# The first batches of a fused attention and FP4 feed-forward layer: the order of the fill changed on four engines

### Which function is being tuned?

```python
g = x @ Wg.T + bg;  v = x @ Wv.T + bv                 # 16 heads of 8
dot  = einsum('bhid,bhjd->bhij', g, g)
corr = dot / (|g_i| * |g_j| + 1e-08) * m              # m: causal window of 128
corr = (corr + 1) / 2
denom = mean(corr, axis=3) + 0.5
fitness = 1 / (denom * sum(1 / denom, axis=2))
attn = softmax(corr * fitness[..., None] * m + (1 - m) * NEG)
x = layernorm(x + (attn @ v) @ Wo.T + bo)

def fp4(x):                                           # blocks of 16 along the last axis
    scale = max(max|xb| / 6, 1e-12)
    return GRID[searchsorted(MID, |xb / scale|)] * sign(xb) * scale
h = silu(fp4(x) @ fp4(w_gate).T) * (fp4(x) @ fp4(w_up).T)
out = layernorm(x + fp4(h) @ fp4(w_down).T)
```

### Which lines change?

- The pads of value slots 2 to 4, cleared before with one memset on GpSimd in step -2, are cleared one slot at a time in steps -1, 0 and 1, with a semaphore of their own that the first use of each slot waits for.
- Batch 0's Newton steps run on VectorE (`newton_0`, in step -2).
- In step -1 TensorE issues batch 1's window sums, the second pair of scores of batch 0 and batch 1's sum of fitness ahead of batch 2's genes and values (before: genes, window sums, scores, sum). The matching exponentials on ScalarE move forward.
- In step 0 GpSimd makes the high half of batch 1's B ahead of batch 2's Newton; VectorE makes its low half ahead of batch 2's `gh`, and takes the sizes of batch 2's genes there.
- The once-only rounding of the weights on VectorE, at the end of steps 0 and 1 before, moves: the scales and the division to just behind the low half of A in step 0; exponent and rounding into step 1 ahead of the attention output, grid and scaling behind the low half of A.

```diff
-            def values_rest():
-                pool.memset(gv[:, 2:GVR, :, H - 1:2 * H, OW:VP], 0.0).then_inc(c_pool, 1)
+            def values_rest(slot):
+                pool.memset(gv[:, slot, :, H - 1:2 * H, OW:VP], 0.0).then_inc(s_pad, 1)
...
-                if live(t + 2):
+                if live(t + 2) and t not in (-2, 0):
                     newton(t + 2)
                 if live(t + 1):
                     pool.wait_ge(s_fit, 8 * (t + 1) + 8)
                     need(pool, s_B, t + 1)
                     pool.tensor_copy(B16[:, :, 0:3:2, :], twice(Bf)).then_inc(s_Bhi, 1)
+                if t == 0:
+                    newton(2)
...
-                if t == -2:
-                    values_rest()
                 if t == -1:
                     bias_rows()
+                if 2 <= t + 3 < GVR:
+                    values_rest(t + 3)
...
                 if t == -1:
                     act.wait_ge(s_far, 3 * (P // KG - 1))
                     exps(0, 0)
+                    exps(0, 1)
...
-                if t == -1:
-                    exps(0, 1)
...
+                    if 2 <= x < GVR:
+                        pe.wait_ge(s_pad, x - 1)
...
+            def genes_values(t):
+                if t == -1:
+                    pe.wait_ge(s_fit, 8 * (t + 2) + 5)
+                else:
+                    after_last(pe, (t - 1, s_attn, t), (t + 1, s_fit, 8 * (t + 1) + 5), (t + 2, s_gvc, t + 3))
...
+            def fitness_sums(t):
+                if t == -1:
+                    pe.wait_ge(s_gvc, t + 3)
+                else:
+                    after_last(pe, (t + 3, s_gvc, t + 4), (t - 1, s_attn, t))
+                pe.wait_ge(s_fit, 8 * (t + 2) + 4)
+                pe.matmul(WA[:, 0:NT * H], onesf[:, :], rden[:, :], start=True, stop=True).then_inc(s_sum, 1)
...
+                if t == -1:
+                    window_sums(t)
+                    scores(0, 1)
+                    fitness_sums(t)
                 if live(t + 3):
+                    genes_values(t)
+                if live(t + 2) and t != -1:
+                    window_sums(t)
                 values(t, 1)
...
-                if t == -1:
-                    scores(0, 1)
-                if live(t + 2):
+                if live(t + 2) and t != -1:
+                    fitness_sums(t)
...
+            def newton_0():
+                y0 = rn[:, :]
+                for k in range(3):
+                    src = seed[:, :].bitcast(F32) if k == 0 else y0
+                    dve.wait_ge(s_rn, 4 * k) if k else dve.wait_ge(s_n2, 3)
+                    dve.tensor_tensor(nt0[:, :], src, src, ALU.mult).then_inc(s_rn, 1)
+                    dve.wait_ge(s_rn, 4 * k + 1)
+                    dve.tensor_tensor(nt0[:, :], nt0[:, :], n2[:, 0, :], ALU.mult).then_inc(s_rn, 1)
+                    dve.wait_ge(s_rn, 4 * k + 2)
+                    dve.tensor_scalar(nt0[:, :], nt0[:, :], -0.5, 1.5, ALU.mult, ALU.add).then_inc(s_rn, 1)
+                    dve.wait_ge(s_rn, 4 * k + 3)
+                    dve.tensor_tensor(y0, nt0[:, :], src, ALU.mult).then_inc(s_rn, 1)
...
-                if t < 0 and live(t + 1):
+                if t < 1 and live(t + 1):
                     low_B(t + 1)
+                if t == 0:
+                    for k in range(3):
+                        gene_size(2, k)
...
+                if t == -2:
+                    newton_0()
                 if live(t + 2):
                     dve.wait_ge(s_rn, 12 * (t + 2) + 12)
...
+                if t == 1:
+                    weights_exponent()
+                    weights_round()
                 if live(t - 1):
                     dve.wait_ge(s_ob, t)
...
                     dve.tensor_tensor(A16[:, :, 2:4, :], twice(gh), A16[:, :, 0:2, :], ALU.subtract).then_inc(s_Alo, 1)
+                if t == 0:
+                    weights_to_scale()
+                if t == 1:
+                    weights_grid()
+                    weights_scaled()
...
-                if t in (-3, -1):
+                if t == -3:
                     for k in range(3):
-                        gene_size(t + 3, k)
+                        gene_size(0, k)
...
-                if t == 0:
-                    weights_to_scale()
-                if t == 1:
-                    weights_exponent()
-                    weights_round()
-                    weights_grid()
-                    weights_scaled()
```

More of the change, by code:

```diff
@@ L242, in layer @@
         s_off = sem("s_off")
+        s_pad = sem("s_pad")
         s_hn = sem("s_hn")
@@ L445, in bias_rows @@
                 pool.tensor_copy(biasp[:, :], bias[:, :]).then_inc(c_pool, 1)
-                pool.wait_ge(c_pool, 24)
+                pool.wait_ge(c_pool, 23)
                 pool.tensor_copy(bias16[0:1, :], biasp[0:1, :]).then_inc(c_pool, 1)
                 pool.tensor_tensor(biasr[:, :], bias[:, :], biasp[:, :], ALU.subtract).then_inc(c_pool, 1)
+                pool.wait_ge(c_pool, 25)
+                pool.tensor_copy(biasp[:, :], biasr[:, :]).then_inc(c_pool, 1)
                 pool.wait_ge(c_pool, 26)
-                pool.tensor_copy(biasp[:, :], biasr[:, :]).then_inc(c_pool, 1)
+                pool.tensor_copy(bias16[32:33, :], biasp[32:33, :]).then_inc(c_pool, 1)
                 pool.wait_ge(c_pool, 27)
-                pool.tensor_copy(bias16[32:33, :], biasp[32:33, :]).then_inc(c_pool, 1)
+                pool.tensor_tensor(biasr[:, :], biasr[:, :], biasp[:, :], ALU.subtract).then_inc(c_pool, 1)
                 pool.wait_ge(c_pool, 28)
-                pool.tensor_tensor(biasr[:, :], biasr[:, :], biasp[:, :], ALU.subtract).then_inc(c_pool, 1)
+                pool.tensor_copy(bias16[64:65, :], biasr[64:65, :]).then_inc(c_pool, 1)
                 pool.wait_ge(c_pool, 29)
-                pool.tensor_copy(bias16[64:65, :], biasr[64:65, :]).then_inc(c_pool, 1)
-                pool.wait_ge(c_pool, 30)
             def newton(x):
@@ L760, in values @@
                     if x == 0:
-                        pe.wait_ge(c_pool, 23)
+                        pe.wait_ge(c_pool, 22)
+                    if 2 <= x < GVR:
+                        pe.wait_ge(s_pad, x - 1)
                 pe.wait_ge(s_exp, H * x + 4 * c + 4)
@@ L809, in turn16 @@
                 i.then_inc(s_done, 1)
+            def genes_values(t):
[3 more added lines that the diff above has]
+                    after_last(pe, (t - 1, s_attn, t), (t + 1, s_fit, 8 * (t + 1) + 5), (t + 2, s_gvc, t + 3))
+                pe.wait_ge(ld_x[(t + 3) % 2], 16 * ((t + 3) // 2 + 1))
+                for k in range(NT):
+                    pe.matmul(WA[:, k * 2 * D:(k + 1) * 2 * D], xT[:, (t + 3) % 2, k * P:(k + 1) * P], wgv[:, :],
+                              start=(k == 0), stop=False)
+                genes = WA[:, :].rearrange("p (n k) -> p n k", n=NT)[:, :, 0:D]
+                if t < 0:
+                    pe.matmul(genes, onesf[0:1, :], bgrow[:, :].rearrange("p (a d) -> p a d", a=1)
+                              .to_broadcast([1, NT, D]), start=False, stop=True).then_inc(s_gv, 1)
+                else:
+                    if t == 0:
+                        pe.wait_ge(c_pool, 29)
+                    pe.matmul(genes, ones16[:, :],
+                              bias16[:, 0:D].rearrange("p (a d) -> p a d", a=1).to_broadcast([P, NT, D]),
+                              start=False, stop=True).then_inc(s_gv, 1)
+                if t == -3:
+                    biases()
@@ new lines, in window_sums @@
+            def window_sums(t):
+                after_last(pe, (t + 1, s_BT, t + 2), (t - 2, s_ln1, 5 * (t - 2) + 1))
+                pe.wait_ge(s_Alo, t + 3)
+                if t == -2:
+                    pe.wait_ge(c_pool, 9)
+                for qt, blks in ((0, ((0, 0),)), (1, ((1, 0), (2, 1)))):
+                    todo = [(blk, kt, r) for blk, kt in blks for r in (0, 2)]
+                    for n, (blk, kt, r) in enumerate(todo):
+                        i = pe.matmul(WB[:, qt * D:(qt + 1) * D], win16[:, blk * P:(blk + 1) * P],
+                                      A16[:, kt * H:(kt + 1) * H, r, :], start=(n == 0), stop=(n == len(todo) - 1))
+                i.then_inc(s_win, 1)
@@ L1267, in _ @@
                     h_scale(t - 3, 0)
-                if t >= 0 and live(t + 1):
+                if t >= 1 and live(t + 1):
                     low_B(t + 1)
```

### What did one profiled run look like?

One profiled execution on the slowest core, in us unless ns is written; L12 is line 12 of the kernel. 1 busy time (PEld: TensorE's weight loads), 2 busy tenths in 40 slices (PEclk: granted clock), 3 DMA queues, 4 the chain that ended last, 5 costly groups with the idle time before them and its releaser, 6 DMA issues.

```text
span 363.5 us, 13495 instructions
## 1 busy us (share of the span) xinstructions
PE 287.2 (79%) x5268; PEld 195.2 (54%) x5268; DVE 266.3 (73%) x765; ACT 237.0 (65%) x531; POOL 183.9 (51%) x467
## 2 busy tenths in 40 slices
PE   6364878689789999999898988989898989873722
PEld 4142555456457575756575655666665646533422
DVE  3534363954888898989898979797989789767631
ACT  2034474346879797979797878787877988621430
POOL 7764150812554647474748484847473334540451
PEclk9999966757999999999999999999999999985765
DMA  4001000100110101010101010101010100000000
GB/s 125 29 3 29 17 4 1 31 2 2 32 31 5 31 18 47 2 46 5 45 4 45 4 45 5 46 5 31 2 33 2 34 19 14 16 0 14 17 15 18
DMA packets 12422, 7.93 MB, mean 22 GB/s; under 512 B 1026, under 2 KB 12356, under 8 KB 12356
## 3 DMA queue, kind: packets, MB, share of 16 engines
q1 hardware_dynamic: 12356, 7.03, 6.7%
HBM read 4.93 MB, written 2.10 MB: 19 GB/s over the span
## 4 chain that ended last, share of the span: by engine, by line
DVE 32%; PE 31%; issue 18%; ACT 8%; POOL 8%; DMA 0%; SPq 0%; POOLq 0%; ACTq 0%; DVEq 0%
PE OT L768 8%; ACT Pm L565 4%; PE WB L807 3%; PE WC L800 3%; PE S L743 3%; DVE hm L1163 3%; PE WA L894 3%; DVE xn L1194 3%; PE WD L801 2%; DVE st L1112 2%; ACT y L571 2%; DVE A L1300 2%; PE WB L792 2%; DVE xn L1202 2%; DVE xn L1204 2%
## 5 line engine op out<-in xcount | busy, mean ns | idle before, releaser
L565 ACT ACTIVATE Pm<-S 128x384 f32<-128x384 f32 x256 | 111.4, 490 | 43.8 <-PE S L749 43.8
L768 PE MATMUL OT<-Pm,gv 128*32 128x256 f32 (+1 forms) x1024 | 58.7, 350 | 0.0
L494 POOL TENSOR_TENSOR hq<-hm,hs 128x352 f32<-128x352 f32 x32 | 25.5, 798 | 62.8 <-DVE hm L1163 62.8
L743 PE MATMUL S<-BT,AT 32*32 32x160 f16 (+4 forms) x2048 | 41.2, 225 | 14.7 <-ACT Pm L565 13.5
L743 PEld LDWEIGHTS S<-BT,AT 32*32 32x32 f16 x2048 | 17.9, 89 | 47.0 <-ACT Pm L565 31.7
L768 PEld LDWEIGHTS OT<-Pm,gv 128*32 128x32 f32 x1024 | 27.8, 113 | 21.2 <-issue 6.5
L749 PE MATMUL S<-mask,ident 32*32 32x96 f16 x1024 | 31.5, 209 | 0.0
L800 PE MATMUL WC<-wguT,xaT 128*128 128x352 f32 x58 | 25.8, 527 | 7.0 <-ACT xaT L653 6.5
L863 PE MATMUL WD<-wdT,hqT 128*128 128x128 f32 (+1 forms) x192 | 28.2, 302 | 1.8 <-ACT hqT L625 1.8
L585 ACT ACTIVATE hu<-hn,off 128x352 f32<-128x352 f32 x32 | 18.8, 592 | 13.0 <-POOL hn L488 13.0
L1145 DVE SCALAR_TENSOR_TENSOR hh<-th,WC 128x352 f32<-128x352 f32 x29 | 14.5, 500 | 17.3 <-ACT th L596 17.3
(11 more groups left out here) (159 smaller groups left out, 709.8 us busy)
## 6 DMA issues: line engine op xcount, KB each, us to landing
xT<-x_turned_dram SPq DMA_DIRECT2D x16, 128.0 KB, 2.3
x_res<-x_dram SPq DMA_DIRECT2D x16, 128.0 KB, 2.2
out_dram<-yo SPq DMA_DIRECT2D x16, 128.0 KB, 2.1
wf<-w_down_dram SPq DMA_DIRECT2D x1, 176.0 KB, 2.6
wgv<-wgv_dram SPq DMA_DIRECT2D x1, 128.0 KB
wf<-w_gate_dram SPq DMA_DIRECT2D x1, 128.0 KB, 2.2
wf<-w_up_dram SPq DMA_DIRECT2D x1, 128.0 KB, 2.2
woT<-wo_dram SPq DMA_DIRECT2D x1, 64.0 KB
```

The costliest lines, as they stand in the source:

```text
L494: pool.tensor_tensor(b3(hq[:, k, 0:I]), b3(hm[:, k]), bc(hs[:, k], QB), ALU.mult).then_inc(s_hq, 1)
L565: act.activation(Pm[:, group % PR, hd % 4, :], S[:, (H * x + hd) % 3, 0:SCW], ACT.Exp, scale=1.0 / ZS).then_inc(s_exp, 1)
L743: pe.matmul(S[k0:k0 + KG, bank, at:at + n], AT[r:r + 32, x % 2, c, q:q + KG], BT[r:r + 32, x % 2, c, q:q + n], start=(kt == 0), stop=False)
L768: i = pe.matmul(OT[VP * g:VP * (g + 1), T - (q1 - q0):T], gv_flat[:, at:at + VP], Pm[:, (GROUPS * x + c) % PR, g, q0:q1], start=(kt == 0 a ...
```

### How long did it take before?

| | us |
|---|---|
| median of 3 runs (lowest, highest) | 364.37 (361.07, 364.43) |
| the profiled execution, its span | 365.38, 363.5 |
| PE busy | 287.2 (79%) |
| VectorE (DVE) busy | 266.3 (73%) |
| ScalarE (ACT) busy | 237.0 (65%) |
| GpSimd (POOL) busy | 183.9 (51%) |
| mean granted TensorE clock | 0.914 of full |

### What did the forecast say?

The fill was taken as bound by a chain through Newton, fitness and the B transposes; 5.2 us (first gains included) and 3.2 us sum to 8.4, plus 3 us for the clock, giving 353 us, range 346 to 358.5.

### Did it help?

The kernel now needs 2.7% less time.

| | before | after |
|---|---|---|
| median of four executions, us (lowest to highest) | 363.84 (361.07 to 364.43) | 354.16 (353.04 to 354.77) |
| ratio, 95% interval | | 0.973 (0.967 to 0.979) |
| profiled execution, its span, us | 365.38, 363.5 | 353.57, 351.9 |
| PE, DVE, ACT, POOL busy, us | 287.2, 266.3, 237.0, 183.9 | 280.9, 266.8, 236.8, 176.2 |
| mean granted TensorE clock | 0.914 | 0.935 |

9.7 us less, where 11.4 had been forecast. Single executions of one kernel differ here by up to some 8 us; the medians take in all of them, the ratios leave out those over 1.5% above their kernel's fastest. A trace, which is of one execution, is read for where the time goes, and the ratios for how much.

The account below looks back on a forecast made before the run.

Parts of the forecast that it names:

- The clear of the pads: Start of the fill: cutting up GpSimd's clear and moving it behind lets VectorE's low half of A start about 2.1 us earlier.
- Batch 0's Newton on VectorE: Start of the fill: twelve VectorE steps of some 0.22 us replace about 4 us on GpSimd, counted at 0.4 us.
- With batch 1's window sums and high half of B ahead of batch 2's work: Fill: batch 1's B transpose moves from 36.75 to about 31.5 us, 5.2 us with the first gains included.
- The weight passes would fall into waits of 4 to 6 us: Fill: the five weight passes holding VectorE 5.4 us at 63.8 us would fit into waits at their new places.
- The wait for the weights: Around 63.8 us: TensorE's 3.19 us wait for the last weight pass would go, counted at 3.2 us.
- The clock: TensorE at 0.50 from 50 to 60 us and from 70: part may return to full clock, 3 us, between 0 and 9.
- Later batches keep what the fill wins: After the first 85 us: same instructions in the same order, so time won in the fill should reach the end.

### Why the prediction came out

The main cause of the 9.7 us: the rounding of the feed-forward weights no longer holds up TensorE at the end of the fill, and because TensorE is not idle there, it no longer drops to half clock behind it. In the traces, from batch 2's to batch 4's copy of the transposed B (one such copy on ScalarE marks each batch), the changed kernel needs 32.1 instead of 40.7 us, 8.5 us less. Of these some 2.7 to 3.2 us are the wait (3.19 us in the trace of before, none after), and the rest, some 5.5, is the clock, which before was half from 68.6 to 85.6 us.

Two runs show it. The weight passes alone, moved in the old kernel, took 6.3 us off by the ratio (4.1 to 8.5), twice the wait. And with the wait left as it was but filled with matmuls that nobody reads, the old kernel was 3.9 us faster by the ratio (1.3 to 6.5), and its trace did the stretch from batch 2 to 3 4.4 us faster. A third supports it: with the passes alone put back in the changed kernel, wait and half clock were back in the trace; three of its four executions took 362.1 to 362.2 us, but one took 355.98, so it sets no price. In both traces that leave TensorE idle in this wait the clock falls in it; in the five in which the wait is gone or filled and the clock was full until there, it does not. The Trainium skill, "TensorE: Matmul & The Clock Gate", Part 1, says that a monitor sets the clock by how busy TensorE has been of late. At this wait the traces agree (idle for 3.2 us, 1.00 before, 0.50 behind); elsewhere they do not plainly: with 31 unread matmuls in the fill of the changed kernel the clock stood at 0.50 from 22 to 39 us while TensorE was busy for 16.72 of the 17 us.

Point by point:

- *The clear of the pads held VectorE's shift and cost 2.1 us.* Right. The shift fell from 2.34 to 0.18 us and the low half of A came 2.1 us earlier. The Trainium skill, "SBUF — State Buffer", Who interferes with whom, says that GpSimd and some VectorE instructions share a port pair which one holds for its whole instruction; the trace of before agrees in that the shift ended at 15.23 us, with the clear at 15.19. But the shift had started at 12.89, 0.25 us ahead of the clear and beside GpSimd's cast of A (12.60 to 13.21), so it was held through the end of one instruction and the whole of the next; no run has the clear moved alone.
- *Batch 0's Newton on VectorE was counted at 0.4 us.* It gave 0.24 us to the unit genes and nothing further on: VectorE next waited 0.20 us for the squares of batch 1. The bound that the prediction saw, the copy of the biases up to 9 us, was there, and twelve steps took 2.6 us as forecast.
- *With batch 1's window sums and high half of B ahead of batch 2's work, TensorE would not wait for batch 1's B: 5.2 us, the gains above included.* The mechanism was right and the size nearly: that transpose came at 32.23 instead of 36.75 us, 4.5 us, with no wait ahead.
- *The weight passes would fall into waits of 4 to 6 us.* This step failed for the first five. In the shortened fill batch 2's window sums were ready when VectorE was still dividing weights, so its fitness came 1.9 us later than with these passes behind it, and TensorE waited 1.21 us. Putting these five passes back shortened the interval from batch 1 to 2 from 19.94 to 18.13 us. With that wait the lead over the kernel before shrank from 4.5 us at batch 1's copy of B to 2.8 at batch 2's. For the other five passes the step was right: VectorE still waited 2.6 us behind the third of them and 2.1 us behind the last.
- *The wait for the weights was counted at 3.2 us.* Right: it went whole.
- *The clock was counted at 3 us, between 0 and 9.* The direction was right and the term too small, 5.5 us behind the weights. The prediction named only the stretches that the column shows at 0.50; by the durations of the matmuls TensorE also ran at half rate in the first 45 us before the change and the first 40 after it, where the column shows 1.00, so a faster start alone did not bring it up.
- *Later batches keep what the fill wins.* Right: the lead was 11.3 us at batch 4 and 11.4 at batch 15.

So the sum came out near for two misses of opposite sign: some 2.4 us too much for the fill up to batch 2 (5.2 forecast, 2.8 left), some 2.5 too little for the clock. That they cancelled is luck. The other miss is between the traces, which differ by 11.6 us, and the medians, which differ by 9.7.

In the interval from batch 1 to 2 the clock's worth can be estimated from five traces. At half rate throughout it took 19.64 us (the changed kernel with the weights put back), with 3 to 4 us at the full rate 18.2 and 18.1 (the old kernel; the changed one with the first five passes put back), with about 7 us of it 16.6 (the old one with the weights moved), and with all but some 4 us of it 15.7 (the changed one with extra matmuls). A microsecond at the full rate went with 0.3 to 0.5 us saved there, though these kernels differ in the order of their work too. The changed kernel, with 3 us at the full rate, took 19.94, some 1.5 us above that line, of which its new wait is 1.21.

What stays open: why the clock rises and falls when it does elsewhere (before the change it also fell at 48 us, where TensorE's longest wait had been 0.69 us), what the fill's new order is worth by itself (the two traces show 2.8 us of lead at batch 2's copy), and why single executions of one kernel part by 5 us or more. Each run has one trace, of one execution.

### What carries over to other kernels?

A wait of TensorE in the fill can cost more than its length, as 3.2 us of wait cost some 8.5 us in these traces: price it with the time at half clock behind it, and test that by filling the wait with matmuls that nothing reads. When work is moved into another engine's idle time, check that the idle time is still there once the rest of the change has shortened it. And read the clock from the durations of like matmuls wherever the column has not yet changed once.

### What did the runs show of the hardware?

- The granted clock in the rows stands at 1.00 from the start of every trace to its first change, while the same value matmuls take 1.51 us there and 0.86 later. By the durations the lower rate, half of the upper, lasts to 45 us in the kernel before, 40 in the changed one, and 58.5 with the weights put back in the changed one. TensorE was busy for 8.36 of 10 us between 30 and 40 us in the changed kernel and was at the lower rate until the end of that stretch.
- A busy TensorE did not have the full clock at once: with unread matmuls in the fill of the changed kernel it was busy for 16.72 of 17 us from 22 to 39 us, with the clock at 0.50 all the while.
- Matmuls whose result nothing reads, put into TensorE's waits, made the kernel faster twice: seven of them in one wait of the old kernel by 3.9 us (1.3 to 6.5), 31 of them in the fill of the changed one by 4.3 us by the medians (ratio 0.959 against 0.973).
